# Rotary attention beside a routed expert layer: operand stacks filled straight from on-chip parts, and the layer norm of later batches spread over four steps

**Profile.** One profiled execution on the slowest core, in us unless ns is written; L12 is line 12 of the kernel. 1 busy time (PEld: TensorE's weight loads), 2 busy tenths in 40 slices (PEclk: granted clock), 3 DMA queues, 4 the chain that ended last, 5 costly groups with the idle time before them and its releaser, 6 DMA issues.

```text
span 684.7 us, 11964 instructions
## 1 busy us (share of the span) xinstructions
PE 575.0 (84%) x3580; PEld 255.9 (37%) x3581; DVE 493.2 (72%) x870; ACT 398.6 (58%) x844; POOL 255.4 (37%) x403
## 2 busy tenths in 40 slices
PE   4457887888888888888988889888999999999783
PEld 2222222222222222222223222112788888888421
DVE  6978588787877879999887788887444444444375
ACT  1003676676676678567687678777444444444491
POOL 4341006103300610521675476562234343344341
PEclk9855899999999999999999999999999999999996
DMA  6674051461355355046046137211212122121194
GB/s 175 152 167 83 1 105 27 113 120 31 94 94 103 78 107 105 1 115 108 29 109 133 59 84 150 70 40 29 60 56 57 58 56 60 54 61 50 51 226 120
DMA packets 63939, 58.06 MB, mean 85 GB/s; under 512 B 7196, under 2 KB 59932, under 8 KB 62348
## 3 DMA queue, kind: packets, MB, share of 16 engines
q1 hardware_dynamic: 59576, 48.63, 31.9%
q0 software_dynamic: 4320, 8.89, 4.2%
HBM read 28.78 MB, written 28.32 MB: 83 GB/s over the span
## 4 chain that ended last, share of the span: by engine, by line
PE 62%; DVE 14%; ACT 14%; issue 4%; DMA 3%; SPq 2%; ACTq 0%; DVEq 0%
PE ps L587 16%; PE ps L620 12%; PE ps L544 11%; ACT probs L713 10%; PE ps L641 7%; DVE negm L907 6%; PE ps L630 3%; PE ps L495 3%; PE ps L557 2%; ACT ctx_sb L753 2%; DVE xn L848 1%; PE ps L474 1%; DVE rope_a L892 1%; DMA k_st<-terms 1%; DVE x_sb L1058 1%
## 5 line engine op out<-in xcount | busy, mean ns | idle before, releaser
L907 DVE TENSOR_REDUCE negm<-ps 128x2 f32<-128x1024 f32 x256 | 309.9, 1220 | 71.6 <-PE ps L557 67.7
L713 ACT ACTIVATE probs<-ps 128x512 f32<-128x512 f32 x512 | 281.6, 599 | 125.6 <-PE ps L544 124.9
L544 PE MATMUL ps<-q_st,k_st 51*128 51x512 bf16 x512 | 172.5, 394 | 42.6 <-ACT probs L713 36.3
L557 PE MATMUL ps<-k_st,q_st 48*128 48x512 bf16 x512 | 170.9, 407 | 12.6 <-DVE negm L907 12.5
L587 PE MATMUL ps<-probs,v_st 128*32 128x512 f32 x1024 | 141.9, 627 | 2.2 <-ACT ctx_sb L753 1.3
L544 PEld LDWEIGHTS ps<-q_st,k_st 51*128 51x128 bf16 x512 | 36.4, 94 | 208.8 <-ACT probs L713 167.9
L1248 POOL DMA_INDIRECT results<-v_stage,y_to x71 | 68.0, 958 | 109.2 <-DVE v_stage L1078 106.5
L620 PE MATMUL ps<-w_sb,xn 128*128 x284 | 95.8, 460 | 0.0
L1085 DVE TENSOR_TENSOR parts<-rest,ps 128x352 f32<-128x352 f32 x71 | 37.0, 521 | 79.0 <-PE ps L620 78.2
L1168 POOL CAST msplit<-negm 128x16 bf16<-128x16 f32 x32 | 6.8, 211 | 231.8 <-DVE negm L907 231.8
L775 ACT COPY parts<-ps 128x256 f32<-128x256 f32 x71 | 26.4, 372 | 87.0 <-PE ps L630 87.0
(11 more groups left out here) (152 smaller groups left out, 536.6 us busy)
## 6 DMA issues: line engine op xcount, KB each, us to landing
terms<-parts SPq DMA_DIRECT2D x32, 192.0 KB
q_st<-terms SPq DMA_DIRECT2D x16, 384.0 KB
k_st<-terms SPq DMA_DIRECT2D x16, 384.0 KB
slots<-blank SPq DMA_DIRECT2D x12, 387.0 KB, 6.8
xt<-slots SPq DMA_DIRECT2D x71, 64.5 KB, 1.8
terms<-parts SPq DMA_DIRECT2D x32, 128.0 KB
w_sb<-in_w SPq DMA_DIRECT2D x16, 176.0 KB
x_sb<-in_x SPq DMA_DIRECT2D x8, 256.0 KB, 4.8
```

The source lines that it names most:

```text
L544: nc.tensor.matmul(score_bank(b, s, j), k_st[par][own, h // 2, kb * P:(kb + 1) * P], q_st[par][own, h // 2, :], start=True, stop=True).the ...
L557: last = nc.tensor.matmul(ps_m[:, 2 * half + hh, :], q_st[mb][own, 2 * mg + pr, qb * P:(qb + 1) * P], k_st[mb][own, 2 * mg + pr, :], start ...
L713: nc.scalar.activation(probs[:, n % 8, :], score_bank(b, s, j), ACT.Exp, scale=float(HD) ** -0.5).then_inc(probs_made, 1)
L907: nc.vector.tensor_reduce(negm[:, g % 2, qb, 2 * pr:2 * pr + 2], ps_m[:, 2 * half:2 * half + 2, :], axis=AX.X, op=ALU.max, negate=True).th ...
```

**Timings so far.**

| what | before |
|---|---|
| time, median of 3 runs (lowest to highest) | 686.67 us (684.88 to 689.74) |
| time of the profiled execution | 686.57 us |
| its span | 684.7 us |
| PE busy | 575.0 us (84%) |
| DVE busy | 493.2 us (72%) |
| ACT busy | 398.6 us (58%) |
| POOL busy | 255.4 us (37%) |
| moved by the hardware queue q1 | 48.63 MB, 59,576 packets |
| 24 to 31 us: PE, DVE, POOL busy; granted clock | 5.64, 6.48, 0.39 us; 0.75 |
| 31 to 39 us: PE, DVE, POOL busy; granted clock | 0.17, 7.50, 6.25 us; 0.71 |
| 100 to 160 us: PE, DVE, ACT, POOL busy; granted clock | 51.34, 47.60, 41.06, 14.53 us; 0.97 |
| median landing of one 64.5 KB load (xt<-slots) | 1.8 us |

**Task.**

```python
B, L, D, H, HD = 8, 512, 128, 16, 8         # batches, positions, width, heads, head width; all float32
E, HID, TOPK = 8, 352, 2                    # experts, hidden width, experts per row

xn = (x - mean(x)) / sqrt(var(x) + 1e-5)
q, k, v = (proj(xn, W) for W in (W_Q, W_K, W_V))        # [B, H, L, HD]
q = q * cos + rotate_half(q) * sin
k = k * cos + rotate_half(k) * sin
attn = softmax(einsum('bhqd,bhkd->bhqk', q, k) / sqrt(HD))
ctx = einsum('bhqk,bhkd->bhqd', attn, v)                # -> [B, L, D]
moe = sum of the two chosen experts' W2 @ (silu(W1 @ xn) * (W3 @ xn)), weighted by the router's softmax
out = x + ctx @ W_O.T + moe
```

**Modification.** Six transfers per half (one per term; the upper and the lower 64 partitions are the halves) carry a bf16 part from `parts` in SBUF straight into the stack, 12 for q and 12 for k per batch, 64 KB each; the scratch tensor in DRAM and its 12 writes and 4 reads go. Each part has its own step of the semaphore, so that its transfers can be issued before the next part is made. In batch 0 the six transfers of k's first part are issued by GpSimd; all others by the sync engine, batch 0's at step 0 of batch -1, and those of batch b + 1 at step 1 of batch b, behind that step's `mrow` transfers. The layer norm of batches 3 to 5 moves from step 14 to steps 6 to 9, one tile of 128 rows in each.

```diff
--- before.py
+++ after.py
@@ -46,7 +46,10 @@
 HALF = P // 2
 
 
-RUNS = [(0, 3, 0), (3, 2, 1), (5, 1, 2)]
+Q_PART, K_PART = (0, 1, 2, 0, 1, 0), (0, 0, 0, 1, 1, 2)
+PARTS = 3
+LOADS = 2 * TERMS * 16
+FIRST_LOADS = 2 * K_PART.count(0) * 16
 CHUNKS = -(-HID // P)
 LAST = HID - (CHUNKS - 1) * P
 
@@ -219,7 +222,6 @@
         results = nc.dram_tensor("results", ((2 * TILES + BLANKS) * P, D), F32).ap()
 
 
-        terms = nc.dram_tensor("terms", (2, 2, 2, TERMS, HD * PAIRS, L), BF16).ap()
 
 
         x_first, x_second, x_rest = sem("x_first"), sem("x_second"), sem("x_rest")
@@ -233,7 +235,7 @@
         max_split, max_rows = sem("max_split"), sem("max_rows")
         misc_filled, misc_emptied = sem("misc_filled"), sem("misc_emptied")
         xn_made, v_placed, q_split, k_split = sem("xn_made"), sem("v_placed"), sem("q_split"), sem("k_split")
-        q_written, k_written, stacks_loaded = sem("q_written"), sem("k_written"), sem("stacks_loaded")
+        q_loaded, k_loaded, k_first = sem("q_loaded"), sem("k_loaded"), sem("k_first")
         rows_kept = sem("rows_kept")
         late_made, late_turned, late_copied, late_logits, logits_kept = (
             sem("late_made"), sem("late_turned"), sem("late_copied"), sem("late_logits"), sem("logits_kept"))
@@ -313,6 +315,19 @@
             t = NT * c
             return y_first[:, t:t + NT] if k == 0 else y_second[c // 2][:, t % (2 * NT):t % (2 * NT) + NT]
 
+        def loads_done(qk, b):
+
+            return LOADS * (b + 1) - (FIRST_LOADS if qk else 0)
+
+        def load_terms(eng, b, qk, part, loaded):
+
+            for t in range(TERMS):
+                if (Q_PART, K_PART)[qk][t] == part:
+                    for hh in (0, 1):
+                        first = HALF * hh + HD * t
+                        eng.dma_start((q_st, k_st)[qk][b % 2][first:first + HD], parts[rows_of(hh, HALF), qk, part, :]
+                                      ).then_inc(loaded, 16)
+
         def peeled(j, d, n):
 
             return isinstance(d, int) and j < n
@@ -331,40 +346,21 @@
                     sp.dma_start(k_st[i][HALF * hh + ROWS:HALF * hh + ROWS + MTERMS].bitcast(F32),
                                  ones_rows).then_inc(ones_loaded, 16)
 
-            def write_parts(b, d):
-
-                if b >= 1:
-                    wait(sp, stacks_loaded, at(4 * 16 * b, 64, d))
-                for qk in (0, 1):
-                    wait(sp, (q_split, k_split)[qk], at(b + 1, 1, d))
-                    for t, n, part in RUNS:
-                        for hh in (0, 1):
-                            own = parts[rows_of(hh, HALF)]
-                            src = own[:, 0, 0:n, :] if qk == 0 else own[:, 1, part:part + 1, :].to_broadcast(
-                                [HALF, n, L])
-                            sp.dma_start(terms[b % 2, qk, hh, t:t + n].rearrange("t r l -> r t l"), src).then_inc(
-                                (q_written, k_written)[qk], 16)
-
             def load_stacks(b, d):
 
                 if b >= 2:
                     wait(sp, scores_made, at(4 * STEPS * (b - 1), 4 * STEPS, d))
                 for qk in (0, 1):
-                    wait(sp, (q_written, k_written)[qk], at(2 * len(RUNS) * 16 * (b + 1), 2 * len(RUNS) * 16, d))
-                    for hh in (0, 1):
-                        dst = (q_st, k_st)[qk][b % 2][rows_of(hh, ROWS)]
-                        sp.dma_start(dst.rearrange("r p l -> r (p l)"), terms[b % 2, qk, hh].rearrange(
-                            "t (d p) l -> (t d) (p l)", d=HD)).then_inc(stacks_loaded, 16)
+                    for part in range(PARTS):
+                        if b == 0 and (qk, part) == (1, 0):
+                            continue
+                        wait(sp, (q_split, k_split)[qk], at(PARTS * b + part + 1, PARTS, d))
+                        load_terms(sp, b, qk, part, (q_loaded, k_loaded)[qk])
 
             def step(b, s, d):
 
-                if s == 0 and -1 <= b < B - 1 and b != 0:
-                    write_parts(b + 1, d)
-                if s == 2 and -1 <= b < B - 1 and b != 0:
-                    load_stacks(b + 1, d)
-                if (b, s) == (-1, 4):
-                    write_parts(1, 0)
-                    load_stacks(1, 0)
+                if (b, s) == (-1, 0):
+                    load_stacks(0, d)
                 if s == 7 and 0 <= b + 1 < E:
                     load_expert(b + 1, d)
                 if s == 6 and 0 <= b < 4:
@@ -384,6 +380,8 @@
                             first = HALF * (j % 2) + ROWS
                             sp.dma_start(q_st[pb][first:first + MTERMS, 2 * (u[3] % GROUPS) + j // 2, :],
                                          mrow[MTERMS * j:MTERMS * (j + 1), :]).then_inc(max_rows, 16)
+                if s == 1 and 0 <= b < B - 1:
+                    load_stacks(b + 1, d)
 
                 if (b, s) == (B - 1, EXPERTS_AT + 1):
                     load_results(range(0, B // 4))
@@ -524,7 +522,10 @@
                 if live and kb == 0:
                     pe.wait_ge(max_rows, at(16 * G * (GROUPS * b + g + 1), 16 * G * GROUPS, d))
                 if find and s % (2 * NT) == 0 and mg == 0:
-                    pe.wait_ge(stacks_loaded, at(64 * (grp // GROUPS + 1), 64, d))
+                    pe.wait_ge(q_loaded, loads_done(0, grp // GROUPS))
+                    pe.wait_ge(k_loaded, loads_done(1, grp // GROUPS))
+                    if grp == 0:
+                        pe.wait_ge(k_first, FIRST_LOADS)
                 if (b, s) == (-1, 8):
                     pe.wait_ge(misc_emptied, ORDER[(b, "krot", 2)] + 1)
                     late_rows()
@@ -832,7 +833,7 @@
                     last = nc.vector.tensor_copy(d2[:, :, 1, :], s2[:, :, 0, :])
                 last.then_inc(rot_made, 1)
 
-            def layer_norm(b, d):
+            def layer_norm(b, d, tiles=range(NT)):
 
                 if b == -2:
                     dve.wait_ge(x_first, 16)
@@ -840,26 +841,28 @@
                 if b == -1:
                     dve.wait_ge(x_second, 16 * 2)
                     statistics(1)
-                if b + 2 >= 1:
+                if b + 2 >= 1 and 0 in tiles:
                     dve.wait_ge(misc_filled, use_no(b - 1, "xnT", 2, d) + 1)
                     dve.wait_ge(rows_kept, at(b + 2, 1, d))
-                for t in range(NT):
+                for t in tiles:
                     nt = bass.ds(at(NT * (b + 2) + t, NT, d), 1)
                     last = nc.vector.tensor_scalar(xn[:, t, :], x_sb[:, nt, :].rearrange("p a n -> p (a n)"),
                                                    mv[:, nt, 0], rstd[:, nt], ALU.subtract, ALU.mult)
-                last.then_inc(xn_made, 1)
+                if NT - 1 in tiles:
+                    last.then_inc(xn_made, 1)
                 if b == -2:
                     rotated_weights()
 
             def split(qk):
 
-                a, rs = rope_a[:, qk, :], rest[:, qk, :]
+                a, rs, made = rope_a[:, qk, :], rest[:, qk, :], (q_split, k_split)[qk]
                 then(nc.vector.tensor_tensor(a, a, rope_b[:, qk, :], ALU.add))
-                then(nc.vector.tensor_copy(parts[:, qk, 0, :], a))
+                nc.vector.tensor_copy(parts[:, qk, 0, :], a).then_inc(made, 1)
+                dve.wait_ge(made, 1)
                 then(nc.vector.tensor_tensor(rs, a, parts[:, qk, 0, :], ALU.subtract))
-                then(nc.vector.tensor_copy(parts[:, qk, 1, :], rs))
-                nc.vector.tensor_tensor(parts[:, qk, 2, :], rs, parts[:, qk, 1, :], ALU.subtract).then_inc(
-                    (q_split, k_split)[qk], 1)
+                nc.vector.tensor_copy(parts[:, qk, 1, :], rs).then_inc(made, 1)
+                dve.wait_ge(made, 2)
+                nc.vector.tensor_tensor(parts[:, qk, 2, :], rs, parts[:, qk, 1, :], ALU.subtract).then_inc(made, 1)
 
             def shared(b, u, d):
                 kind, rel = u[2], u[3]
@@ -887,7 +890,7 @@
                     place()
                 else:
                     if kind == "q" and b + rel >= 1:
-                        dve.wait_ge(k_split, at(b + rel, 1, d))
+                        dve.wait_ge(k_split, at(PARTS * (b + rel), PARTS, d))
                     dst = (rope_a if kind in "qk" else rope_b)[:, 0 if kind[0] == "q" else 1, :]
                     nc.vector.tensor_tensor(dst, bank(b, kind), (cos_sb if kind in "qk" else sin_sb)[:],
                                             ALU.mult).then_inc(misc_emptied, 1)
@@ -914,8 +917,10 @@
                     reduce(0)
                 if (b, s) == (-2, 0):
                     layer_norm(-2, 0)
-                if s == 14 and 0 <= b + 1 < B - LATE - 2:
-                    layer_norm(b + 1, d)
+                if 6 <= s < 10 and 0 <= b + 1 < B - LATE - 2 and b >= 0:
+                    layer_norm(b + 1, d, (s - 6,))
+                if (b, s) == (-1, 14):
+                    layer_norm(0, d)
                 if (b, s) == (-2, 6):
                     layer_norm(-1, 0)
                 if (b, s) == (-1, 6):
```

(20 more changed lines are left out.)

**Outcome.** The kernel now needs 9.3% more time.

The changed kernel takes 751.08 us (746.43 to 752.24) against 687.49 us before, a ratio of 1.093 (95% interval 1.089 to 1.097): 64 us slower. The profiled execution took 752.24 us, its span is 750.3 us.

A forecast was written before the change was run, and what follows sets the result against it. The prediction took TensorE and the exponentials to set the step in the steady stage. From 686.7 us it took 2.4 for the lead-in and 8.3 for the layer norm, and added 2 for the sync engine: 678 us, range 672 to 685.

The forecast's parts named there:

- The layer norm at step 14: Steady stage: it holds up VectorE's maxima and costs 2.78 us, three times, 8.3 us, which moving it should win.
- The straight transfers are in place near 32 us: Lead-in: transfers start while VectorE still splits; in place near 32 us instead of 38.83 us, winning some 2.4 us.
- VectorE caps the gain: Lead-in: VectorE is busy with statistics until 38.98 us, so only some 2.4 us of TensorE's wait can be won.
- The rows of step 5 land about 0.7 us late: Sync engine's queue: step 5's rows land at about 150.7 us, wanted at 150; 0.3 us lost per batch, 2 in all.
- its main risk: Sync engine: an issue of the new form takes 0.75 us, rows come 3 us late in seven batches, 21 us; time 695 us.
- The sum: Batch 1, from near 126 us: 2 us, 4 small issues, 24 of 0.65 us to 146, step 5's four to 149, landing 150.7.
- Nothing waited for the round trip after the lead-in: After the lead-in: writing to DRAM and reading back leaves the queues, but nothing waited for it; no gain counted.

**Why the prediction was wrong.**

**What the measured outcome came from.** The kernel went from 687 to 751 us because in each of the seven batches that load the next stacks, TensorE waited for the rows of maxima of step 5 (57.4 us of waits in the run, 0.3 us before), which are issued and land behind the 24 new stack transfers. From batch 1 to batch 2 it took 64.8 us, against 54.7 us with the layer norm moved alone. Two causes add up on that path. The first and larger: issued by the sync engine into 8 partitions each, the transfers drain at 69 GB/s, slower than the 98 GB/s at which they are issued, and the last small transfer lands 8.24 us after its issue. With the same transfers aimed at 16 partitions (a layout that gives other scores) it landed after 1.72 us, TensorE's wait in batch 1 fell from 8.47 to 2.11 us, and the kernel took 707 us, 44 us less. The second: the 24 issues hold the sync engine for some 16 us; with 12 of them given to GpSimd in addition, the batches were as long as with the layer norm moved alone (54.68 against 54.70 us) and the kernel took 684 us.

**The layer norm at step 14 costs 2.78 us, three times, 8.3 us.** Right. With that move alone the kernel took 679.0 us against 686.5 us, 7.5 us less; from batch 1 to 2 it took 54.70 instead of 57.70 us, from 2 to 3 54.69 instead of 57.60 us.

**The straight transfers are in place near 32 us, and 2.4 us of the lead-in are won.** Wrong. The prediction timed the issues and took the landing to follow soon behind them. The transfers were issued from 17.0 us on, but landed at 41.9 us, and the first maxima began 3.06 us later than before, 5.5 us off the forecast. Aimed at 16 partitions, the same transfers let the maxima begin at 39.56 us, 1.9 us earlier than before, at the bound set by VectorE's statistics: that part of the argument, that VectorE caps the gain, held. But even such a head start was worth little further on: with 16 partitions and k's transfers issued by GpSimd the maxima began 2.1 us earlier than with the layer norm moved alone (40.43 against 42.53 us), and step 4 of batch 1 only 0.3 us earlier (132.33 against 132.67 us).

```profile
39.30 0.23 DVE L824 RECIPROCAL rstd<-root 128x12 f32<-128x12 f32 x1
39.56 9.14 DVE L910 TENSOR_REDUCE negm<-ps 128x2 f32<-128x1024 f32 x8
```

This is the timeline of VectorE in the kernel with 16 destination partitions: the maxima follow its statistics with no wait for a transfer.

**The rows of step 5 land about 0.7 us late; 0.3 us lost per batch, 2 us in all.** This is the step that failed, and it was in the right place: the prediction named the sync engine's queue and the rows of maxima, as its main risk too. But the new transfers cost 72 us (751 against 679 us with the layer norm moved alone), and even the risk was put at 21 us, by an issue of 0.75 us, which didn't happen: an issue took 0.65 us. Why rows that are 0.7 us late should cost only 0.3 us, the prediction doesn't say. Three things were mis-sized.

- The landing. The sum had the rows land about 2 us after their last issue (149 to 150.7 us); measured were 8.24 us. Whether the data drains as fast as it is issued was never asked. The trace before had rates only of transfers with 48 or 64 partitions on the SBUF side (195 GB/s for the writes to DRAM), and none with 8.
- The issues. Their own length was right (0.65 us each; 15.8 us for 24), but the first ones start later in the step than the 2 us assumed: before, the small transfers of step 1 began at 129.21 us, where the sum had them 2 us into a step 1 that began near 126 us. From the start of those to the landing of step 5's, the kernel with 16 partitions took 22.6 us (126.20 to 148.84 us), which is what the prediction's terms come to (128 to 150.7 us, 22.7 us); what TensorE left for it was about 20.5 us (before: 129.21 us to step 8 at 149.72 us). So even with a free queue the loss is 2.1 us of waiting, not 0.3.
- What a wait costs. The kernel with 16 partitions waits 18.7 us for the rows in all and is 28 us slower than the one with only the layer norm moved. After each of its seven waits in the batches the first eight matmuls of L588 (probabilities times v) take 1.91 to 1.94 us instead of 1.06 us; in batch 1 the granted clock stood at 0.50, its lower level, from 151 to 153 us. That this makes up the whole difference was not isolated.

**Nothing waited for the round trip after the lead-in.** Right, and the point of the case: before, the 12 writes were issued near the end of the batch before, when their parts were ready (at 116.6 us, ahead of batch 1), and only 4 reads stood between the small transfers. The sync engine and step 8 of TensorE in the timeline of the kernel before:

```profile
116.60 7.81 SPq L345 DMA_DIRECT2D terms<-parts  x12
129.21 2.80 SPq L385 DMA_DIRECT2D q_st<-mrow  x4
132.11 1.99 SPq L356 DMA_DIRECT2D q_st<-terms  x2
134.14 0.89 SPq L356 DMA_DIRECT2D k_st<-terms  x2
144.02 2.76 SPq L385 DMA_DIRECT2D q_st<-mrow  x4
149.72 0.39 PE L544 MATMUL ps<-q_st,k_st 51*128 51x512 bf16 x1
```

The scratch tensor was slack that let the transfers be issued early. Straight into the stack, none can start before the last score of the batch that still uses that stack, and in the changed order all 24 fall between the small transfers of steps 1 and 5. No run put the small transfers into a queue of their own, or spread the 24 around them.

What stays open is why a busy DMA engine moves only 8 GB/s in the sync engine's transfers into 8 partitions and 21 GB/s into 16. The 8 partitions alone don't make it so: transfers of the same shape issued by GpSimd moved 122 GB/s at a DMA share of 0.48, 16 GB/s per busy engine, in packets of 4 KB. The Trainium skill, "SBUF — State Buffer", section "Door 1: The DMA port swizzle", has four neighbouring partitions share a port, so that 8 partitions reach two ports and 16 reach four. The trace of the sync engine's transfers agrees in direction, 69 against at least 98 GB/s; no run here varied the ports apart from the number of engines.

**What to carry to other kernels.**

Before moving a transfer into a queue that also carries small, awaited ones, work out three numbers: the issues times their length, the bytes over the rate that this very shape drains at, and the time until the next awaited transfer. Take the rate from a transfer with as few partitions on its narrow side as the new one, issued by the same engine; less traffic in all is no gain if what is left is narrower. And a detour through DRAM may be what allows half of the work to be done early: see what the direct way has to wait for before taking the detour out.

**What was not expected of the hardware.**

- Transfers of 64 KB from the sync engine, from 64 partitions into 8, moved 69 GB/s at a DMA share of 0.54, and into 16 partitions 98 GB/s at a share of 0.29, the rate of their issues: 8 and 21 GB/s per busy engine. Issued by GpSimd, the first form moved 122 GB/s at a share of 0.48.
- In the changed layout, 12 transfers from GpSimd and 12 from the sync engine went side by side, with no wait for the rows of maxima in batches 0 to 5, and a GpSimd issue of 64 KB took no longer than one of the sync engine (6.68 us for 12, against 7.89 us).
- Even after TensorE's short wait of 2.11 us in batch 1 (16 partitions) the work was slower, and not at once: single matmuls of L545 took 0.39 us right after it, as at full clock, the eight of L588 that began 1.9 us later took 1.94 us, and the next eight, 4.5 us behind those, 1.07 us.
